# Three float32r passes, W streamed per batch and one scale per batch in a routed low-rank layer with a gated feed-forward

### What does this kernel compute?

```
base   = x @ W.T                                     # 1024 x 1024, f32
logits = x @ Wr.T + 5 * onehot(language id)          # 8 experts
topw, topi = top_k(logits, 2);  gates = softmax(topw) at topi
y      = base + 2 * sum over e of gates[e] * (x @ A[e].T) @ B[e].T     # rank 16 per expert
h      = silu(y @ Wg.T) * (y @ Wu.T)                 # Wg, Wu: 3584 x 1024, f16
out    = x + h @ Wd.T                                # Wd: 1024 x 3584, f16
```

### What does the change do?

- **Base, routing and low-rank products** use float32r operands. Each f32 operand is split on chip into a part rounded to float32r (ScalarE copies into a float32r tile) and the rest (a subtraction), and a product is three matmuls, high by high, high by low, low by high, into one bank. For routing, A and Wr stand side by side as high and low parts, so high x meets 272 columns and low x meets 136. There is no f16 split of x and W any more, no scales for them, and no unit work.
- **W is streamed** once per batch through three slots (w_hi and w_raw; the rest overwrites w_raw). For the next batch three blocks of W and all of x are loaded and split beside gate-up; the other five blocks beside base. GpSimd does the subtractions (VectorE those of batch 0's x).
- **One scale per batch for y**: maxima are taken over a whole block as it arrives, GpSimd reduces one column, and scales are single values (`sc`) that ScalarE applies in its copies and silu and VectorE as scalar operands. GpSimd has no work left in gate-up's tiles or in down.
- **Order**: route 0, base 0, then for each batch gate-up, route and base of the next batch, down. Settle 0 stands between base 0 and gate-up 0. Gate-up uses all eight banks as four pairs; base and down use four of them.
- **Batch 0's h is split late**: gate-up 0 keeps the product in f32 (`hf`) and takes the weights' maxima from gate-up's own ring (VectorE); the rescaling and the split into h run during base 1, on VectorE and ScalarE. The separate loads for the maxima are gone.
- **Down** leaves PSUM in two VectorE instructions that scale and add.

The core of the diff:

```diff
+            def load_w(b, o):
+                c = OC * b + o
+                if c >= W_SLOTS:
+                    sp.wait_ge(s_main, c - W_SLOTS + 1)
+                sp.dma_start(w_raw[:, c % W_SLOTS], W[o]).then_inc(d_w[c % W_SLOTS], 16)
...
+                if b + 1 < NB:
+                    for o in range(W_SLOTS, OC):
+                        load_w(b + 1, o)
+                    load_gu(b + 1, 0)
...
             def route(b):
...
+                        MM(banks[:, t, 0:2 * RC], x_hi[:, k, t * P:(t + 1) * P],
+                           ar[:, k].rearrange("p a c -> p (a c)"), start=(k == 0), stop=False,
+                           skip_group_check=True)
+                        mm = MM(banks[:, t, 0:RC], x_lo[:, k, t * P:(t + 1) * P], ar[:, k, 0],
+                                start=False, stop=(k == KC - 1), skip_group_check=True)
...
+            def mains(b, o):
+                c = OC * b + o
+                pe.wait_ge(s_wlo, c + 1)
...
+                for k in range(KC):
+                    MM(bank, w_hi[:, i, k, :], x_hi[:, k, :], start=(k == 0), stop=False, skip_group_check=True)
+                    MM(bank, w_hi[:, i, k, :], x_lo[:, k, :], start=False, stop=False, skip_group_check=True)
+                    mm = MM(bank, w_lo[:, i, k, :], x_hi[:, k, :], start=False, stop=False, skip_group_check=True)
+                mm.then_inc(s_main, 1)
...
+            def base(b):
+                for o in range(OC):
+                    mains(b, o)
+                    if o == 1:
+                        turn(b)
+                    if o == 2:
+                        lora(b, 0)
+                        lora(b, 1)
+                    if o >= 2:
+                        lora(b, o)
...
+            route(0)
+            base(0)
+            for b in range(NB):
+                gateup(b)
+                if b + 1 < NB:
+                    route(b + 1)
+                    base(b + 1)
+                down(b)
...
+            def rescale(m):
+                V.tensor_scalar(hf[:, m], hf[:, m], wmax[:, 2:3], None, ALU.mult).then_inc(s_rs, 1)
+
+            def low(n, source):
+                b, m = divmod(n, MC)
+                dve.wait_ge(s_hhi, n + 1)
+                V.scalar_tensor_tensor(out=h[:, m, 1, :], in0=h[:, m, 0, :], scalar=-LO_SHIFT, in1=source,
+                                       op0=ALU.mult, op1=ALU.add).then_inc(s_hlo, 1)
+
+            def late_split(first, end):
+
+                for m in range(first, end):
+                    if m + 1 < MC:
+                        rescale(m + 1)
+                    low(m, hf[:, m])
+
+            def base(b):
                 if b == 1:
...
+                    largest_weight()
+                    dve.wait_ge(s_hf, MC)
+                    rescale(0)
+                    late_split(0, 4)
+                route(b)
+                if b == 1:
+                    late_split(4, 10)
+                turned_low(b)
+                for o in range(OC):
+                    if b == 1:
+                        late_split(10 + 18 * o // OC, 10 + 18 * (o + 1) // OC)
+                    chunk_max(b, o)
...
+            def base(b):
+                if b == 1:
+                    late_high(0, 5)
+                route(b)
+                if b == 1:
+                    late_high(5, 8)
+                w_high(b, 3)
+                if b == 1:
+                    late_high(8, 11)
+                turned_high(b)
+                w_high(b, 4)
```

More of the change, by code:

```diff
@@ L34 @@
 F32 = mybir.dt.float32
+F32R = mybir.dt.float32r
 F16 = mybir.dt.float16
@@ L72, in adaln_ffn @@
     K_LOG = K.bit_length() - 1
-    assert K == 1 << K_LOG and ER == P and OC == KC
-    assert KC * T * 4 == GU_SLOTS * 2 * KC * P * 2
+    assert K == 1 << K_LOG and ER == P and OC == KC and OC == 8 and NB == 4
     C_LOG = Y_TOP + 1 - 2 * (K_LOG + Y_TOP + 2)
[L80 to L135, removed]
@@ L199, in adaln_ffn @@
[L199 to L208, removed]
+        banks = ctx.enter_context(nc.psum_tensor("banks", [P, 2 * SETS, BANK], F32))
@@ L241, in adaln_ffn @@
[L241 to L255, removed]
-        s_chain = sem("s_chain")
[L258 to L280, removed]
-                        if b == 0 and o == 0:
-                            take(("turn", b), 1, [(s_hgT, b + 1)])
-                if phase == "down":
-                    for o in range(OC):
-                        take(("down", OC * b + o), 2, [(s_dhi, OC * b + o + 1), (s_dlo, OC * b + o + 1)])
-            return plan
@@ L393, in _ @@
                         load_xr(d + 2)
-                    if o == 3 and b + 1 < NB:
-                        for m in range(GU_SLOTS):
-                            load_gu(b + 1, m)
+                    if o < GU_SLOTS - 1 and b + 1 < NB:
+                        load_gu(b + 1, o + 1)
             for i in range(OUT):
@@ new lines, in settle @@
+                dve.wait_ge(s_ysc, 2 * b + 1)
+                V.tensor_scalar(sc[:, b, 1:2], y_max[:, 1:2], 2.0 ** -Y_TOP, None, ALU.mult).then_inc(s_ysc, 1)
+                dve.wait_ge(s_ysc, 2 * b + 2)
+                for k in range(KC):
+                    dve.wait_ge(s_yhi, KC * b + k + 1)
+                    if k == 0 and b:
+                        dve.wait_ge(s_u, MC * b)
+                    V.scalar_tensor_tensor(out=y_lo[:, k, :], in0=y_raw[:, k, :], scalar=sc[:, b, 0:1],
+                                           in1=y_hi[:, k, :], op0=ALU.mult, op1=ALU.subtract).then_inc(s_ylo, 1)
@@ L712, in down @@
+                    tile = work[:, n % WORK, :]
+                    if m == 0:
+                        dve.wait_ge(s_dh, OC * b)
+                    V.scalar_tensor_tensor(out=tile, in0=u, scalar=sc[:, b, 2:3], in1=sg[:, n % SG, :],
+                                           op0=ALU.mult, op1=ALU.mult).then_inc(s_hf, 1)
+                    low(n, tile)
             def down(b):
@@ L770, in base @@
-            def base(b, first, end):
-                if first == 0 and b != 1:
-                    turn(b)
-                if b == 1 and first == 0:
-                    return
-                for o in range(first, end):
-                    copy_chunk(b, o)
-            def settle(b):
-                if b == 0:
-                    turn(1)
+                S.copy(hgT_hi[:], banks[:, 0, :]).then_inc(s_hth, 1)
+            def copy_chunk(b, o):
+                act.wait_ge(s_y, OC * b + o + 1)
+                if o == 0 and b:
+                    act.wait_ge(s_u, MC * b)
+                S.copy(y_raw[:, o, :], banks[:, base_bank(o), :]).then_inc(s_yc, 1)
@@ L823, in _ @@
-            for phase, b, *span in PHASES:
-                {"route": route, "base": base, "settle": settle, "gateup": gateup,
-                 "down": down}[phase](b, *span)
+                    act.wait_ge(s_g, n + 1)
+                    if n >= SG:
+                        act.wait_ge(s_hf, n - SG + 1)
+                    S.activation(sg[:, n % SG, :], banks[:, g_bank(n), :], ACT.Silu,
+                                 scale=sc[:, b, 1:2]).then_inc(s_sg, 1)
+                    if b:
+                        if m == 0:
+                            act.wait_ge(s_dl, OC * b)
+                            act.wait_ge(s_dh, OC * b)
+                        act.wait_ge(s_hf, n + 1)
+                        high(n, work[:, n % WORK, :])
@@ new lines, in gateup @@
+                    if b + 1 < NB:
+                        if m in SPLIT_X:
+                            x_high(b + 1, SPLIT_X[m])
+                        if m in SPLIT_W:
+                            w_high(b + 1, SPLIT_W[m])
+            ar_high(0)
+            x_high(0, 0)
+            x_high(0, 1)
+            ar_high(1)
+            for k in range(2, KC):
+                x_high(0, k)
+            w_high(0, 0)
+            act.wait_ge(d_bt, 16)
+            S.copy(bt_hi[:], bt_raw[:]).then_inc(s_bthi, 1)
@@ L828, in _ @@
+            w_high(0, 1)
+            w_high(0, 2)
+            base(0)
+            settle(0)
+            for b in range(NB):
+                gateup(b)
+                if b + 1 < NB:
+                    base(b + 1)
+                    settle(b + 1)
         @block.gpsimd
@@ L871, in down @@
-            def down(b):
-                for o in range(OC):
-                    d = OC * b + o
-                    tile = o_sb[:, d % OUT, :]
-                    pool.wait_ge(s_dlo, d + 1)
-                    G.tensor_tensor(tile, tile, out_inv[:, b % 2, :], ALU.mult).then_inc(s_dun, 1)
-                    pool.wait_ge(s_dun, d + 1)
-                    pool.wait_ge(d_xr[d % XR], 16 * (d // XR + 1))
-                    G.tensor_tensor(xr[:, d % XR, :], tile, xr[:, d % XR, :], ALU.add).then_inc(s_dres, 1)
@@ L881, in _ @@
-            for phase, b, *span in PHASES:
-                if phase not in ("route", "base"):
-                    {"settle": settle, "gateup": gateup, "down": down}[phase](b)
+                if b + 1 < NB:
+                    for o in range(W_SLOTS, OC):
```

(2 more changed lines are left out.)

763 lines of the change are left out of this document (337 added, 426 removed).

### What does the profiler show before the change?

The page is one execution under the profiler, slowest core; times in us unless marked ns, Lnnn a source line. Parts: engine busy times, 40 slices in busy tenths (PEclk is TensorE's granted clock), DMA queues, the critical chain, the costliest instruction groups (busy, mean ns, idle before and its releaser), DMA issues.

```text
span 1441.9 us, 15312 instructions
## 1 busy us (share of the span) xinstructions
PE 1412.3 (98%) x6384; PEld 658.1 (46%) x6384; DVE 506.5 (35%) x751; ACT 299.1 (21%) x486; POOL 299.8 (21%) x278
## 2 busy tenths in 40 slices
PE   3999999999999999999999999999999999999998
PEld 3544444445444444445444444444444444444443
DVE  0897443444511434321441234322251122332111
ACT  0001222442100223222010123322010022222100
POOL 0000111662222134110022114311022212111222
PEclk9999999999999999999999999999999999999999
DMA  8543422230251322230035122222025122223231
GB/s 306 175 135 115 144 74 73 73 110 1 79 180 56 131 80 81 73 110 1 0 121 179 44 74 84 77 74 80 0 80 180 55 73 79 83 73 110 71 117 68
DMA packets 58916, 134.20 MB, mean 93 GB/s; under 512 B 7520, under 2 KB 8544, under 8 KB 58464
## 3 DMA queue, kind: packets, MB, share of 16 engines
q1 hardware_dynamic: 56592, 132.67, 27.4%
q10 hardware_dynamic: 2256, 0.56, 0.2%
HBM read 124.82 MB, written 8.39 MB: 92 GB/s over the span
## 4 chain that ended last, share of the span: by engine, by line
PE 91%; POOL 3%; DVE 2%; DMA 2%; issue 1%; ACT 1%; ACTq 0%; POOLq 0%; DVEq 0%
PE gu_banks L490 47%; PE mix_banks L506 27%; PE mix_banks L464 7%; PE mix_banks L454 6%; PE gu_banks L422 2%; PE mix_banks L444 2%; DMA ar_sb<-WrT 2%; POOL work L851 1%; DVE o_sb L691 1%; POOL w_sb L857 1%; DVE work L695 1%; POOL o_sb L868 1%; POOL x_sb L857 0%; ACT w_sb L804 0%; ACT x_sb L804 0%
## 5 line engine op out<-in xcount | busy, mean ns | idle before, releaser
L490 PE MATMUL gu_banks<-y_hi,gu_ring 128*128 128x512 f16 x1792 | 679.2, 379 | 0.0
L490 PE MATMUL gu_banks<-y_lo,gu_ring 128*128 128x512 f16 x1792 | 679.2, 379 | 0.0
L490 PEld LDWEIGHTS gu_banks<-y_lo,gu_ring 128*128 128x128 f16 x1792 | 175.3, 98 | 211.6 <-issue 0.3
L490 PEld LDWEIGHTS gu_banks<-y_hi,gu_ring 128*128 128x128 f16 x1792 | 175.3, 98 | 211.6 <-issue 0.2
L851 POOL TENSOR_TENSOR work<-work,y_s 128x512 f32<-128x512 f32 x112 | 141.8, 1266 | 567.1 <-DVE work L695 545.7
L506 PE MATMUL mix_banks<-h_lo,down_ring 128*128 128x512 f16 x896 | 198.6, 379 | 0.0
L506 PE MATMUL mix_banks<-h_hi,down_ring 128*128 128x512 f16 x896 | 198.6, 379 | 0.0
L697 DVE TENSOR_TENSOR work<-work,h_hi 128x512 f32<-128x512 f32 x112 | 77.6, 693 | 251.1 <-ACT h_hi L794 251.1
L794 ACT CAST h_hi<-work 128x512 f16<-128x512 f32 x112 | 69.2, 618 | 418.0 <-POOL work L851 418.0
L695 DVE TENSOR_TENSOR work<-gu_banks,work 128x512 f32<-128x512 f32 x112 | 77.3, 691 | 218.4 <-PE gu_banks L490 215.8
L506 PEld LDWEIGHTS mix_banks<-h_lo,down_ring 128*128 128x128 f16 x896 | 87.7, 98 | 106.7 <-issue 1.7
(11 more groups left out here) (82 smaller groups left out, 550.3 us busy)
## 6 DMA issues: line engine op xcount, KB each, us to landing
gu_ring<-Wg SPq DMA_DIRECT2D x112, 256.0 KB, 2.7
gu_ring<-Wu SPq DMA_DIRECT2D x112, 256.0 KB, 3.0
down_ring<-Wd SPq DMA_DIRECT2D x32, 896.0 KB, 5.2
xr<-xT SPq DMA_DIRECT2D x32, 256.0 KB, 4.9
outT<-o_sb SPq DMA_DIRECT2D x32, 256.0 KB, 4.0
down_ring<-Wg SPq DMA_DIRECT2D x28, 256.0 KB, 2.8
down_ring<-Wu SPq DMA_DIRECT2D x28, 256.0 KB, 3.1
x_sb<-xT SPq DMA_DIRECT2D x3, 2048.0 KB, 10.4
```

The source lines that it names most:

```text
L490: mm = nc.tensor.matmul(gu_banks[:, bank, :], gu_ring[:, slot, side, k, :], part[:, k, :], start=(k == 0 and i == 0), stop=(k == KC - 1 an ...
```

### What were the times without the change?

| | us |
|---|---|
| three runs | 1440.91, 1443.26, 1443.59 (median 1443.26) |
| profiled execution, span from first to last instruction | 1441.9 |
| TensorE busy | 1412.3 (98%) |
| VectorE, ScalarE, GpSimd busy | 506.5, 299.1, 299.8 |

### Did it help?

The edit saved 1.7% of the run time.

| | median of runs, us | ratio to before, 95% interval |
|---|---|---|
| before | 1442.09 (1440.56 to 1443.59) | |
| changed kernel | 1417.58 (1417.5 to 1419.35) | 0.983 (0.9816 to 0.9844) |

A forecast was written before the change was run, and what follows sets the result against it. The prediction took the kernel as a TensorE-bound stream of matmul passes with little slack; -20.3 - 6.8 + 0 - 15.5 + 6.9 + 1.9 = -33.8 us gave a median of 1409.5, rounded to 1410 us, range 1390 to 1435.

The forecast's parts named there:

- Base and low-rank: Base blocks all at 5.18 us in float32r, -20.3 us; 96 low-rank matmuls at 0.216 us, -6.8 us.
- two-pass rival: A 512-column float32r matmul takes two passes, 0.43 us, giving about 1606 us in all; chance 0.10.
- Routing: Routing stages of batches 1 to 3 stay at 7.4 us each: 0, bounds -5.7 to +11.
- The bound from the old records: Old f32 routing records show a load sustained in 0.116 us at most; two per pair make 7.4 us a stage.
- Start: First base matmul at 17 us instead of 34.86, plus 2.4 of slow clock: -15.5 us; bounds 15 and 29.
- the slow stretch that was added: At the start, 2.4 us of slow clock after TensorE's wait, counted within the -15.5.
- Hole before gate-up 0: Batch 0's settle, no longer covered, leaves TensorE idle 4.5 us, plus 2.4 of slow clock: +6.9 us.
- Turn of batch 0: No term for batch 0's turned tile; a wait for VectorE's turned tile was expected in base 1 alone.
- the 1.64 us row: Profile row: a scalar_tensor_tensor that took 0.75 us alone took 1.64 beside a GpSimd tensor_tensor.
- Base 1: Batch 0's late split during base 1: 5.5 us of wait and 1.7 of clock, against 3.6 + 1.7 before: +1.9.
- VectorE's own lateness: In base 1 the turned tile's low half ends at 26.5 us, wanted at 23.5: a 3.0 us wait.
- W streamed: Beside base, a W block's load and split take 7.8 us under 11.7 of TensorE work: hidden, 3.9 us of room.

The follow-up runs named there:

- e7_pace: One execution of a kernel holding only streams of 96 matmuls, no ratio; 512-column float32r took 0.2271 us each, f32 0.860.
- e5_f16_base: Changed kernel with its 864 base and low-rank matmuls fed from f16 views of the same tiles; 1412.17 us, ratio 0.9779.
- e4_before_wr: Kernel before, with only the router weights landed in one contiguous piece, issued first and copied beside A on chip; 1432.05 us, ratio 0.9924.
- e2_hold_w3: Changed kernel with GpSimd's W subtractions for batch 1's base held until VectorE finished the turned tile's low part; 1417.95 us, ratio 0.9827.
- e6_w_late: Changed kernel with the five late W loads of each batch started one base block later; 1426.30 us, ratio 0.9885.
- e1_setup_early: Changed kernel with VectorE's five set-up steps (ids, bias) moved ahead of the low part of B; 1415.18 us, ratio 0.9809.

### Why was the prediction right, and where it was off?

The direction, the mechanism and the range held; the size was off by 8 us. Part of the closeness is luck: five terms came out 14.7 us worse than forecast, and two others, for reasons of their own, 5.1 better. By its own steps:

- *Base and low-rank, -27.1 forecast, -17.5 measured.* The step that failed is the price of a float32r matmul: the forecast took it as 0.216, one of f32's passes. It costs 0.2268, 13 ns above its columns where f16 has 2.7 (e7_pace, e5_f16_base); that is far from the 0.43 of the two-pass rival, which is out. The term was mis-sized by 864 x 0.011 = 9.5 us. The Trainium skill (FP8 and Floating Point Precision, TensorE Precision Notes) sets 4-byte values cut to FP22 against four passes for true FP32; it names neither float32r nor a number of passes for the cut values, so the one pass was the forecast's own reading, and the 0.2268 bears it out.
- *Routing, 0 forecast, +1.0 measured.* The bound from the old records, 0.116 for a matmul with its load, held for the short one, 0.111; the long one takes 0.125, since its 272 columns alone are 0.113. A pair is 0.237 for the 0.232 of the forecast.
- *Start, -15.5 forecast, -17.1 measured.* Right, for the reason given, as e4_before_wr shows for its larger part; the slow stretch that was added came in routing's first half, where pairs start 0.44 apart until 13.3 us and 0.24 after that (the granted clock is listed as 1.00 for both), beside the wait for W's first block, and not in base.
- *Hole before gate-up 0, +6.9 forecast, +7.6 measured.* Right in both parts, 4.6 us for 4.5 and 3.0 of clock for 2.4.
- *Turn of batch 0, nothing forecast, +3.4 measured.* The forecast put this wait at nothing without a reason: it weighed the 1.64 us row for base 1 alone and expected a wait for the turned tile only there. GpSimd subtracts three blocks of W in a row there, and VectorE's small steps wait for it.
- *Base 1, +1.9 forecast, -1.6 measured.* The hole came where it was expected, 2.0 for 5.5 us. Of the two causes forecast, VectorE's own lateness (3.0) did not come, since without the W subtraction beside it no wait is left there (e2_hold_w3); GpSimd's (2.5) did. Away from GpSimd's subtractions the low parts took 0.68 each, so the rule that two non-bf16 SBUF sources halve such an instruction (the Trainium skill, Vector Engine (DVE) Microarchitecture Reference, "Points that are easy to get wrong") is contradicted here too.
- *W streamed.* Hidden, with more room than the 3.9 us forecast, by the count under e6_w_late: 12.9 of cover against 7.2, where the forecast had 11.7 against 7.8.

Left open: why the same hole costs slow clock in one execution and not in the next; no run here settles it.

### What carries over to other kernels?

Price a number format by a stream of its own before counting passes: 11 ns on each of 864 matmuls was the largest error here. Before crediting a redesign, try its smallest part alone in the old kernel; here a change of one load's layout and place gave 11 of 24 us to the old kernel. Where a kernel has several short holes in TensorE's stream, close them together and judge them together, and look first at what VectorE does beside GpSimd.

### What did the runs show of the hardware?

- At full granted clock a float32r matmul took columns/2.4 ns plus 12 to 13.5 ns from 256 to 512 columns and 0.111 us for 136; an f16 one columns/2.4 + 2.7 ns at 256 (e7_pace).
- A VectorE instruction, however small, can wait for nearly a whole GpSimd tensor_tensor: 0.16 became 2.37 us for eight values in each partition (e1_setup_early and the changed kernel).
- In the profiled executions of the changed kernel and its variants, 15 of 16 holes of 2.0 to 4.6 us were followed by 1.3 to 3.0 us of lost time at half clock, and one, of 3.4 us, by none; with no hole above 1 us behind the start, five executions agreed within 0.5 us.
